# A residual add shared differently by two engines, and a loop left rolled, in the last stage of a cross-attention and expert block

## The diff under test

ScalarE's part of the last stage was written out 16 times (`o` was a Python number); now it is a hardware loop of four passes, each with four blocks. VectorE adds the residual to two of a block's four parts in place of one, GpSimd to two in place of three.

```diff
-            for o in range(4):
+            with act.Fori(0, 4) as o:
                 for k in range(4):
                     act.wait_ge(p_y, 4 * o + (k + 1))
                     for m in range(4):
...
                 dve.wait_ge(v_sc, 4 * o + (c + 1))
-                nc.vector.tensor_tensor(YN[:, k, 0:1, :], YN[:, k, 0:1, :], X[:, bass.ds(16 * o + 4 * c, 1), :],
+                nc.vector.tensor_tensor(YN[:, k, 0:2, :], YN[:, k, 0:2, :], X[:, bass.ds(16 * o + 4 * c, 2), :],
                                         ALU.add).then_inc(v_out, 1)
...
             def add_x(o, c):
-                yn = YN[:, c % 4, 1:4, :]
+                yn = YN[:, c % 4, 2:4, :]
                 pool.wait_ge(v_sc, 4 * o + (c + 1))
-                nc.gpsimd.tensor_tensor(yn, yn, X[:, bass.ds(16 * o + (4 * c + 1), 3), :], ALU.add).then_inc(g_out, 1)
+                nc.gpsimd.tensor_tensor(yn, yn, X[:, bass.ds(16 * o + (4 * c + 2), 2), :], ALU.add).then_inc(g_out, 1)
```

## The program it belongs to

```python
# x, ctx: 128 batches x 64 rows x 128 features, float32
x = x + xattn(layernorm(x), ctx, ctx, Wq, Wk, Wv, Wo)          # causal, 16 heads of 8
z = layernorm(x)
rw = softmax(z.mean(axis=1) @ Wr + br)                         # per batch, 8 experts, top 2
out = sum over the two experts of cw * (gelu(z @ W1 + b1) @ W2 + b2)
y = out + z
x = x + (y - mean(y)) / sqrt(var(y) + 1e-5) * gamma + beta     # the last stage
```

## Where the time went without the edit

| what | value |
|---|---|
| time, median of three runs | 643.96 us (643.29 to 645.02) |
| time of the profiled execution | 643.96 us |
| its span | 642.3 us |
| TensorE, VectorE, ScalarE, GpSimd busy in the span | 92%, 87%, 80%, 68% |
| last stage, first centring matmul to the end | 609.25 to 642.3 us |
| VectorE, ScalarE, GpSimd busy in 620.10 to 626.10 us | 5.58, 5.84, 3.98 of 6.00 us |

### Its profile

The page is one execution under the profiler, slowest core; times in us unless marked ns, Lnnn a source line. Parts: engine busy times, 40 slices in busy tenths (PEclk is TensorE's granted clock), DMA queues, the critical chain, the costliest instruction groups (busy, mean ns, idle before and its releaser), DMA issues.

```text
span 642.3 us, 18813 instructions
## 1 busy us (share of the span) xinstructions
PE 591.8 (92%) x4465; PEld 447.3 (70%) x4465; DVE 556.4 (87%) x1538; ACT 515.8 (80%) x1156; POOL 439.5 (68%) x687
## 2 busy tenths in 40 slices
PE   4999999999999999999999942899999999999783
PEld 2677777777777777777777721678888887888672
DVE  3999999999999999999999955788888888888767
ACT  3788888888888888888888743978888887898595
POOL 5678988888898888889888782644444444444245
PEclk9999999999999999999999985799999999999987
DMA  3010100101010010000002001213222332232125
GB/s 100 26 33 11 34 25 8 33 24 30 11 30 27 8 33 24 28 13 28 13 8 73 2 2 33 69 55 94 84 73 61 94 95 58 60 92 60 53 89 174
DMA packets 55583, 30.02 MB, mean 47 GB/s; under 512 B 4856, under 2 KB 54528, under 8 KB 55552
## 3 DMA queue, kind: packets, MB, share of 16 engines
q1 hardware_dynamic: 55120, 29.47, 15.7%
q10 hardware_dynamic: 432, 0.20, 0.1%
HBM read 13.00 MB, written 4.19 MB: 27 GB/s over the span
## 4 chain that ended last, share of the span: by engine, by line
PE 85%; DVE 6%; issue 3%; ACT 2%; DMA 1%; SPq 1%; ACTq 1%; POOL 1%; DVEq 1%; POOLq 0%
PE bank L347 17%; PE bank L359 9%; PE bank_pair L372 7%; PE bank L344 6%; PE bank L385 6%; PE bank L473 5%; PE bank L474 5%; PE bank L475 5%; PE bank_pair L488 5%; PE bank_pair L487 5%; PE bank_pair L486 5%; PE bank L333 3%; PE bank L321 2%; PE bank L325 2%; DVE gelu L955 2%
## 5 line engine op out<-in xcount | busy, mean ns | idle before, releaser
L1072 POOL TENSOR_TENSOR probs<-probs,row_sum_recip 128x512 f32<-128x512 f32 x128 | 133.5, 1043 | 39.2 <-DVE row_sum_recip L789 35.2
L347 PE MATMUL bank<-k_by_head,q_by_row_group 128*128 128x256 f32 x512 | 132.5, 381 | 0.0
L1125 POOL CAST gathered<-z_hi_lo (+1 forms) x114 | 45.2, 432 | 115.2 <-PE bank L475 105.7
L670 ACT ACTIVATE gelu<-bank,b_expert 128x512 f32<-128x512 f32 x144 | 98.2, 688 | 27.0 <-PE bank L475 21.0
L580 ACT ACTIVATE probs<-scores_shifted 128x512 f32<-128x512 f32 x128 | 80.5, 629 | 39.6 <-DVE scores_shifted L783 38.8
L347 PEld LDWEIGHTS bank<-k_by_head,q_by_row_group 128*128 128x128 f32 x512 | 99.0, 193 | 14.3 <-issue 0.3
L773 DVE TENSOR_REDUCE row_max<-bank 128x8 f32<-128x512 f32 x128 | 87.8, 686 | 17.1 <-PE bank L347 14.1
L905 DVE SCALAR_TENSOR_TENSOR zT_then_yT<-bank_pair,slot_weight,zT_then_yT x288 | 74.7, 283 | 18.1 <-issue 17.4
L589 ACT ACTIVATE probsT<-bank 128x512 f32<-128x512 f32 x128 | 76.4, 597 | 13.9 <-PE bank L359 8.7
L776 DVE TENSOR_REDUCE row_sum<-probs 128x8 f32<-128x512 f32 x128 | 86.3, 674 | 0.3 <-ACT probs L580 0.2
L783 DVE TENSOR_TENSOR scores_shifted<-bank,row_max 128x512 f32<-128x512 f32 x128 | 86.5, 676 | 0.0
(11 more groups left out here) (165 smaller groups left out, 1210.1 us busy)
## 6 DMA issues: line engine op xcount, KB each, us to landing
gathered<-z_hi_lo SPq DMA_DIRECT2D x187, 64.0 KB, 1.8
x_res<-in_x SPq DMA_DIRECT2D x16, 256.0 KB, 2.7
ctxT_pair<-in_ctxT SPq DMA_DIRECT2D x32, 128.0 KB, 2.0
w_raw<-in_w SPq DMA_DIRECT2D x16, 256.0 KB, 3.0
out<-gelu SPq DMA_DIRECT2D x16, 256.0 KB, 2.2
gathered<-z_hi_lo ACTq DMA_DIRECT2D x3, 64.0 KB, 1.9
wq<-in_wq SPq DMA_DIRECT2D x1, 64.0 KB, 2.3
wk<-in_wk SPq DMA_DIRECT2D x1, 64.0 KB, 2.2
```

The source lines that it names most:

```text
L347: mm = nc.tensor.matmul(ps[:, 256 * rp:256 * rp + 256], QR[:, par, s, 2 * rp:2 * rp + 2, :].rearrange("p a k -> p (a k)"), KM[:, par, s, : ...
L670: nc.scalar.activation(G[:, c, :], bank[c][:, :], ACT.Gelu, bias=b1e).then_inc(a_g if c == 0 else a_gp, 1)
L1072: nc.gpsimd.tensor_tensor(pp, pp, RC[:, k % 2, :].unsqueeze(2).to_broadcast([128, 8, S]), ALU.mult).then_inc(g_norm, 1)
```

## Expected

The prediction took VectorE to bound the last stage. Net 1.6 us for the moved add and 0.6 us for stalls from table loads gave 643.96 + 1.6 + 0.6 = 646.2 us, range 644.0 to 648.6.

## Timing with the edit

Slower: a run takes 1.1% more time than it did.

With the change the kernel takes 651.57 us (median; 650.01 to 652.18) against 643.98 before (643.29 to 645.02): a ratio of 1.0113, 95% interval 1.0098 to 1.0128, or 7.3 us more (6.3 to 8.2). The profiled execution took 649.7 us, with a span of 648.0. So the stage is compared by its own stretches, not by the two totals.

The account below looks back on a forecast made before the run.

Parts of the forecast that it names:

- one load in each pass: ScalarE's loop in the last stage: a 1.28 us table load in each of four passes, the first already paid.
- waits of 0.4, 0.1 and 0.1 us: Last stage, fifth block and two later passes: stalls from the part of the 1.28 us load not hidden, together 0.6 us.
- 1.9 us for the longer adds: VectorE in the last stage: 14 of 16 adds grow from 128 to 256 elements per partition, 0.139 us each.
- the 0.39 us: Fifth block: of the 0.85 us by which the square root starts ahead of the reciprocal, about 0.39 is needed anyway.
- The case of two loads: ScalarE's loop: squares and square root want different tables, two loads a pass make ScalarE the bound; 650 us or more, one in ten.
- VectorE's pace: Last stage: VectorE sets the pace, reciprocals 1.51 us apart against 1.35 for ScalarE's square roots; longer adds cost 1.9 us.
- The saving at the end: After the last block, the end hangs on GpSimd's last add and store; the shorter add saves about 0.3 us.

## Looking back

### Why the prediction was wrong, and what held

**The main cause.** Written as a hardware loop of four passes, ScalarE's part loads its function tables twice in every pass, once ahead of the squares and once ahead of the square root: eight loads of 1.283 us where there was one. A pass of four blocks takes ScalarE 8.25 us, against 5.42 before (square roots of the first and fifth block at 613.82 and 619.24 us). ScalarE, which ran ahead of VectorE, now sets the pace, and VectorE waits 1.81, 1.54 and 1.52 us for the first square root of passes two to four. The kernel took 651.57 us in place of 643.98, a rise of 7.3 us (6.3 to 8.2) by the ratio of the runs. With the loop kept and the loads gone from its body, by writing its first pass out, the kernel took 645.51 us in place of 651.57; with one square root of a constant ahead of the whole loop, 644.80. With the loop alone and the add left as it was, it took 649.74.

**The step that failed.** The prediction put one load in each pass, ahead of the square root, and by that had ScalarE's pass at 6.7 us against VectorE's 6.6, with waits of 0.4, 0.1 and 0.1 us. The second load, ahead of the squares, with about 0.25 us for the loop's turn, which the prediction didn't count, made the pass 8.25 us and the waits some 5.1 us in all. By the traces the forecast's terms, 1.9 us for the longer adds, 0.6 for the waits and 0.3 saved at the end, measured 1.9, 5.1 and nothing. The direction was right, the size was not. A smaller slip changed little: the 0.39 us that the prediction set between a square root and its reciprocal as needed in any case isn't in the rows named for it; it is the distance from the first square root to the first reciprocal before the change (613.82 to 614.21 us). The case of two loads stood in the prediction with a chance of one in ten and a time of 650 us or more; the range left it out. The profile before didn't show what would be placed in a loop. It showed that the squares ran without a load both before and after the square root's table had come in, and from that one load a pass looked enough:

```profile
611.36 0.28 ACT L691 ACTIVATE squares<-bank 128x128 bf16<-128x128 f32 x1 [7.87 <-PE bank L517]
...
612.52 1.28 ACT L695 ACT_TABLE_LOAD   x1
613.82 0.30 ACT L695 ACTIVATE ln_std<-ln_var,eps 128x4 f32<-128x4 f32 x1
614.02 0.26 ACT L691 ACTIVATE squares<-bank 128x128 bf16<-128x128 f32 x1
```

It wasn't how the loads were placed: at the head of a loop that is entered behind Gelu and turns behind a square root, the squares got a load of their own. That the difference between the loop's entry and its turn brought the load is a reading, but it fits both cures, since writing out the first pass and a square root ahead of the loop each make its entry and its turn alike, and each left no load in the body. Which table the squares' load brings in isn't in the trace.

**The load's price.** The Trainium skill, "ScalarE: Activation LUTs", section "What ACT_TABLE_LOAD costs", states about 1283 ns for a load, and this case's loads took 1283. It adds a drain, for some 2.66 us at each switch. The traces don't agree with that part here: two loads lengthened a pass by 8.25 - 5.42 = 2.83 us, of which 2.57 are the loads themselves. The other 0.26 is what a turn of the loop took without any load in it: with the first pass written out, ScalarE's square roots lay 1.61 us apart across the turn in place of 1.36.

**VectorE's pace held.** The prediction said that VectorE bound the stage before, and that 14 longer adds of 0.139 us cost 1.9 us. With the add moved alone the sixteen blocks took 1.84 us more between the first reciprocal and the last, and the kernel 2.1 us more (1.2 to 3.1).

**The saving at the end failed.** The prediction took 0.3 us off for GpSimd's shorter last add. GpSimd's last add did end sooner, 0.73 us after its start in place of 1.06, but the store also waits for VectorE's last add, and that became the later one. From the last reciprocal to the end it stayed at 5.5 us. The timeline of the changed kernel at its end:

```profile
644.07 0.73 POOL L1148 TENSOR_TENSOR gelu<-gelu,x_res 128x256 f32<-128x256 f32 x1 [0.92 <-DVE gelu L955]
644.14 0.95 DVE L963 TENSOR_TENSOR gelu<-gelu,x_res 128x256 f32<-128x256 f32 x1
```

The add of VectorE that usually takes 0.42 us took 0.95 here, beside GpSimd's, and ended at 645.09, after GpSimd's at 644.80.

**The two parts don't add up.** In the traces the moved add alone lengthens the sixteen blocks by 1.8 us, the loop alone by 6.6, both together by 7.0. Once ScalarE sets the pace, what VectorE does longer is mostly done in the time in which it would wait.

### What to carry to other kernels

When a piece of ScalarE's program is rolled into a loop, compare the function whose table is in place at the loop's entry with the one in place at its turn, and count the table loads in the body: each runs in every pass. Where they differ, make them alike, by one activation of the right function ahead of the loop, best where ScalarE waits anyway. Weigh such loads against the engine's lead per pass: here 2.57 us of loads and 0.25 of the loop's turn met a lead of 1.2 us (6.6 against 5.4).

### What the runs showed of the hardware

In the changed kernel VectorE's last add, with both inputs in SBUF, started 0.07 us after one of GpSimd and took 0.95 us in place of 0.42. With ScalarE's loop but the add shared as before, one part and three, the order at the end is the other way round:

```profile
645.95 0.28 DVE L963 TENSOR_TENSOR gelu<-gelu,x_res 128x128 f32<-128x128 f32 x1
646.02 1.06 POOL L1148 TENSOR_TENSOR gelu<-gelu,x_res 128x384 f32<-128x384 f32 x1 [0.52 <-DVE gelu L955]
```

VectorE started 0.07 us first and took its usual 0.28 us, and GpSimd's took 1.06 in place of its mean 1.00. The kernel before shows the same 1.06. With two parts each, VectorE started second and took 0.95 us both in the changed kernel and with the add moved alone. The Trainium skill, "SBUF — State Buffer", section "Who interferes with whom", says that VectorE and GpSimd contend for one pair of ports under an exclusive lock; VectorE's 0.5 us more, in the order of start, agree with that. GpSimd's 0.06 us more are less than the 0.21 us for which VectorE's add was still running. All of this was read from the traces only, and no run isolates it. In the middle of the stage VectorE's adds stayed at 0.41 or 0.42 us; there each starts about 0.27 us ahead of a GpSimd add (642.15 and 642.42 us).

The time up to the first reciprocal also varied where the program is the same: from the first centring matmul it was 4.96 us before (609.25 to 614.21) and 4.20 us with the add moved alone (609.29 to 613.49). Nearly all of that lies in TensorE's first block: the first squares started 2.11 us after its first matmul in one and 1.35 us in the other. The mean granted clock of TensorE from 609.3 to 614.3 us was 0.50 in the first and 0.66 in the second. So 0.50 (the lower of the two levels, 1.2 GHz) held through the first stretch, and the clock rose within the second. A difference of 0.8 us of this kind is not far from the moved add's whole effect (1.8), which is why the pace was read from reciprocal to reciprocal.
